# The mixer's SiLU by tanh, one unit at a time, with its product on VectorE

### What does this kernel compute?

```python
xBCzA = jnp.einsum('bld,ed->ble', input_, in_proj_w)      # (2, 2048, 2112)
xBC, z = xBCzA[..., :1536], xBCzA[..., 1536:2048]
y = causal_conv1d(xBC, conv1d_weight)                     # 4 taps per channel
xBC = jax.nn.silu(y + conv1d_bias)                        # 12 tiles of 128 channels
x, Bm, Cm = xBC[..., :512], xBC[..., 512:1024], xBC[..., 1024:]
y_ssm = ssd_chunk_scan(x, -dt, Bm, Cm, 128)               # 16 chunks, a state is carried
yf = y_ssm + D * x / dt
out = einsum('bld,ed->ble', yf * jax.nn.silu(z + z_bias), out_proj_w)   # 4 tiles of z
```

### Which lines change?

The weights of the convolution, its bias and the gate's bias are halved once (a new 128x64 tile, `halves`). The convolution and the gate's eviction then leave x/2 in place. For tiles 16 to 63, ScalarE writes tanh(x/2) to one of two new buffers, in unit tile - 16, and one unit later VectorE computes (tanh + 1) * x/2 in place. The first 12 tiles keep the SiLU, with scale 2; the gate's first group is as it was.

```diff
+        tanhs = b.sb("tanhs", [P, 2, GROUP])
+        halves = b.sb("halves", [P, 5 * CONV + 4])
...
-        conv_w = small[:, 0:4 * CONV].rearrange("p (t k) -> p t k", k=4)
-        conv_b, z_b = small[:, 4 * CONV:5 * CONV], small[:, 5 * CONV:5 * CONV + 4]
+        conv_w = halves[:, 0:4 * CONV].rearrange("p (t k) -> p t k", k=4)
+        conv_b, half_z_b = halves[:, 4 * CONV:5 * CONV], halves[:, 5 * CONV:5 * CONV + 4]
+        z_b = small[:, 5 * CONV:5 * CONV + 4]
...
         def silus_of(n):
-            if n < 0:
-                return {-8: (0, 2), -7: (2, 4), -6: (4, 7), -5: (7, 9), -4: (9, 12)}.get(n, (0, 0))
-            tile = n + AHEAD - 5
-            return (tile, tile + 4) if tile % 4 == 0 and tile < UNITS else (0, 0)
+            return {-8: (0, 2), -7: (2, 4), -6: (4, 7), -5: (7, 9), -4: (9, 12)}.get(n, (0, 0))
+        def half_of(tile):
+            g, j = tile // 16, tile % 16
+            return xbc[:, j, g % 2 * GROUP:(g % 2 + 1) * GROUP] if j < CONV else gate[:, g % 2, j - CONV]
...
                         nc.scalar.activation(gate[:, g % 2, z], projected, ACT.Identity,
-                                             bias=z_b[:, z:z + 1]).then_inc(gate_read, 1)
+                                             bias=half_z_b[:, z:z + 1], scale=0.5).then_inc(gate_read, 1)
...
                 for tile in range(*silus_of(n)):
+                    act.wait_ge(conv_read, tile + 1)
+                    nc.scalar.activation(half_of(tile), half_of(tile), ACT.Silu, scale=2.0).then_inc(final, 1)
+                if 0 <= n < UNITS - 16:
+                    tile = n + 16
                     g, j = tile // 16, tile % 16
                     if j < CONV:
                         act.wait_ge(conv_read, CONV * g + j + 1)
-                        at = g % 2 * GROUP
-                        half = xbc[:, j, at:at + GROUP]
                     else:
                         act.wait_ge(gate_read, 4 * g + j - CONV + 1)
-                        half = gate[:, g % 2, j - CONV]
-                    nc.scalar.activation(half, half, ACT.Silu).then_inc(final, 1)
+                    if n >= 2:
+                        act.wait_ge(final, finished(g, j - 1))
+                    nc.scalar.activation(tanhs[:, tile % 2], half_of(tile), ACT.Tanh).then_inc(tanh_ready, 1)
...
+            v.wait_ge(small_in, 16)
+            nc.vector.tensor_scalar(halves[:], small[:], 0.5, None, ALU.mult).then_inc(halves_ready, 1)
...
+                if 1 <= n < UNITS - 15:
+                    tile = n + 15
+                    v.wait_ge(tanh_ready, n)
+                    nc.vector.scalar_tensor_tensor(half_of(tile), tanhs[:, tile % 2], 1.0, half_of(tile), ALU.add, ALU.mult).then_inc(final, 1)
```

More of the change, by code:

```diff
@@ L161, in mixer_phase @@
          du_ready, bt_done, btok_ready, cb_done, cb_ready, off_done, st_done, state_ready, reset_ready, off_read,
-         y_ready, yt_done, gated, yg_hi_ready, yg_lo_ready, out_done, bn_done, stat_done, stage_done, stage_read, out_read, inverse_ready, d_ready, mags_ready, mags_done, limits_ready) = (b.sem(n) for n in (
+         y_ready, yt_done, gated, yg_hi_ready, yg_lo_ready, out_done, bn_done, stat_done, stage_done, stage_read, out_read, inverse_ready, halves_ready, tanh_ready, d_ready, mags_ready, mags_done, limits_ready) = (b.sem(n) for n in (
             "init x_hi_ready x_lo_ready proj_done begun conv_read gate_read wrapped taps final bias_set "
@@ L165, in mixer_phase @@
             "du_ready bt_done btok_ready cb_done cb_ready off_done st_done state_ready reset_ready off_read "
-            "y_ready yt_done gated yg_hi_ready yg_lo_ready out_done bn_done stat_done stage_done stage_read out_read inverse_ready d_ready mags_ready mags_done limits_ready").split())
+            "y_ready yt_done gated yg_hi_ready yg_lo_ready out_done bn_done stat_done stage_done stage_read out_read inverse_ready halves_ready tanh_ready d_ready mags_ready mags_done limits_ready").split())
         (w_step_in, masks_in, small_in, wo_in, rows_in, log_done, signs_ready, step_exp_done, one_plus_ready, back_ready, rest_of_e, ln_done,
@@ L620, in _ @@
             act.wait_ge(small_in, 16)
+            act.wait_ge(halves_ready, 1)
             act.wait_ge(init, 6)
@@ L869, in body @@
                         if g == 0:
-                            v.wait_ge(small_in, 16)
+                            v.wait_ge(halves_ready, 1)
                             nc.vector.tensor_copy(xbc[:, :, 0:SPILL], conv_b[:, :, None].broadcast_to([P, CONV, SPILL])).then_inc(bias_set, 1)
```

### Where does the old version spend its time?

How to read it: one execution, slowest core, us unless ns; L and a number is a source line. 1 busy time by engine, 2 the same in 40 slices (tenths; PEclk the granted TensorE clock), 3 DMA queues, 4 the chain that set the end, 5 groups by cost and what they waited for, 6 DMA issues and landing times. The chain is left out here.

```text
span 742.3 us, 14590 instructions; the slowest of 8 cores (724.8 to 742.3 us)
## 1 busy us (share of the span) xinstructions
PE 635.2 (86%) x5432; PEld 508.0 (68%) x5432; DVE 524.9 (71%) x1106; ACT 380.2 (51%) x659; POOL 333.0 (45%) x301
## 2 busy tenths in 40 slices
PE   5888899998999999989885499987997978698994
PEld 4766677666676766667664478876897766577883
DVE  3878888589875988563773588764998667645556
ACT  4685676777766777763541244431774501251220
POOL 4755756656564666554783220000554316212231
PEclk9999999999999999985996689998997999999998
DMA  8210100000000000040000500003241000000000
GB/s 238 95 28 6 33 14 13 14 13 6 13 14 13 14 13 7 12 140 13 14 20 1 187 1 0 1 1 112 96 141 59 2 2 1 2 1 1 1 0 29
DMA packets 32182, 25.44 MB, mean 34 GB/s; under 512 B 16248, under 2 KB 27828, under 8 KB 32112
## 3 DMA queue, kind: packets, MB, share of 16 engines
q1 hardware_dynamic: 30496, 22.90, 10.5%
q10 hardware_dynamic: 1616, 1.61, 0.7%
HBM read 23.18 MB, written 1.31 MB: 33 GB/s over the span
## 5 line engine op out<-in xcount | busy, mean ns | idle before, releaser
L797 POOL TENSOR_TENSOR mix_decay<-mix_decay,mix_cb 128x512 f32<-128x512 f32 x128 | 160.9, 1282 | 35.5 <-ACT mix_cb L656 22.5
L885 DVE SCALAR_TENSOR_TENSOR mix_xbc<-mix_ps_proj,keep_small,mix_xbc 128x512 f32<-128x512 f32 x144 | 107.8, 750 | 12.5 <-ACT mix_xbc L677 8.5
L608 ACT ACTIVATE mix_decay<-mix_ps_decay 128x1024 f32<-128x1024 f32 x64 | 65.8, 1028 | 51.4 <-PE mix_ps_decay L503 51.3
L975 DVE TENSOR_TENSOR mix_state<-mix_state,mix_sums 64x256 f32<-64x256 f32 x64 | 51.1, 798 | 24.0 <-PE mix_ps_off L522 23.0
L74 PE MATMUL mix_ps_proj<-keep_x_hi,keep_w_hi 128*128 128x512 f32 x120 | 57.1, 476 | 9.3 <-DVE mix_xbc L885 5.8
L368 PE MATMUL mix_ps_misc<-mix_decay,mix_x_blocks 128*32 128x128 f32 x1024 | 43.4, 289 | 15.5 <-POOL mix_decay L797 10.0
L677 ACT ACTIVATE mix_xbc<-mix_ps_proj,keep_small 128x512 f32<-128x512 f32 x48 | 37.3, 778 | 32.3 <-PE mix_ps_proj L76 32.3
L990 DVE TENSOR_TENSOR mix_y<-mix_y,mix_ps_diag 64x128 f32<-64x128 f32 x128 | 36.4, 284 | 21.7 <-PE mix_ps_diag L467 18.5
L75 PE MATMUL mix_ps_proj<-keep_x_lo,keep_w_hi 128*128 128x512 f32 x120 | 49.9, 416 | 0.0
L76 PE MATMUL mix_ps_proj<-keep_x_hi,keep_w_lo 128*128 128x512 f32 x120 | 49.9, 416 | 0.0
L2162 POOL TENSOR_TENSOR moe_h_lo<-moe_h,moe_h_hi 128x512 fp32r<-128x512 f32 (+1 forms) x20 | 22.3, 1123 | 59.2 <-ACT moe_h_hi L2138 59.2
(11 more groups left out here) (445 smaller groups left out, 1901.4 us busy)
## 6 DMA issues: line engine op xcount, KB each, us to landing
sum_gu_raw<-w_gate_up SPq DMA_DIRECT2D x8, 512.0 KB, 3.9
keep_mov<-parts_scratch SPq DMA_DIRECT2D x192, 4.0 KB
all_u<-x_groups SPq DMA_DIRECT2D x4, 512.0 KB, 11.4
mix_xbc<-w_proj SPq DMA_DIRECT2D x4, 512.0 KB, 12.3
mix_x_res<-x SPq DMA_DIRECT2D x16, 128.0 KB, 2.0
sum_d_raw<-w_down SPq DMA_DIRECT2D x8, 256.0 KB, 4.3
keep_stat<-parts_scratch SPq DMA_DIRECT2D x96, 8.0 KB
mix_xbc<-w1T SPq DMA_DIRECT2D x1, 768.0 KB, 5.1
```

Of the source, the lines that this page charges most:

```text
L608: nc.scalar.activation(decay[:, unit % 2], ps_decay[:], ACT.Exp).then_inc(exp_done, 1)
L797: mm = nc.gpsimd.tensor_tensor(d4[:, t], d4[:, t], cb[:, sc % 2, g:g + 1, :].broadcast_to([P, 8, Q]), ALU.mult)
L885: mm = nc.vector.scalar_tensor_tensor(to, ps_proj[:, tile % 2], conv_w[:, j, 3 - d:4 - d], to, ALU.mult, ALU.add)
L975: nc.vector.tensor_tensor(st, st, el.broadcast_to([64, 4, 8, HP]), ALU.mult).then_inc(state_ready, 1)
```

### How fast was the old version?

| what | value |
|---|---|
| median of 3 runs | 741.69 us (741.59 to 742.78) |
| the profiled execution's own time | 744.07 us |
| its span on the slowest core (core 4) | 742.3 us |
| spans of the 8 cores | 724.8 to 742.3 us |
| busy over the whole span, PE / DVE / ACT / POOL | 635.2 / 524.9 / 380.2 / 333.0 us |
| first and last SiLU of a convolution tile (L724) | 39.3 and 307.3 us |
| one SiLU of 128x512 (L724), median | 616 ns |

### What was predicted before the run?

TensorE bounds the kernel before, with VectorE expected to take over as the bound after the change. 17 us lost on VectorE's chunks less 8 us given back on TensorE gives +9, predicted as 750 us, range 734 to 767.

### Faster or slower?

The edit cost 3.4% of the run time.

The changed kernel takes 766.91 us (median of 4 runs, 765.21 to 769.20) against 741.64 us for the kernel before in the same comparison: a ratio of 1.0336, interval 1.0294 to 1.0378. It is 25 us slower. The spans of its cores are 750.5 to 767.4 us; the profiled execution took 769.2 us.

A forecast was written before the change was run, and what follows sets the result against it.

The forecast's parts named there:

- The step that failed: Sum over the mixer's 12 chunks: 17 us lost with VectorE as bound, 8 us given back on TensorE, net +9 us.
- TensorE sets the pace, VectorE is close behind.: Where tiles are made, 200 to 300 us: PE busy 91.5 us, DVE 79.6, so at most 8.5 us in 100 to win.
- VectorE takes over as the bound: In the chunks with the 48 products, DVE was expected to replace TensorE as bound, each chunk growing by about 1.4 us.
- ScalarE isn't the bound, 8 us are given back on TensorE.: Removing 31 us of ACT table loads and the SiLU pile shortens waits of DVE and PE; 8 us returned on PE.
- A product costs 0.65 + 0.35 = 1.0 us.: Each new VectorE product: 0.65 us plus 0.35 us waiting while POOL works, both operands in SBUF; 48 us in all.
- VectorE's idle time is nearly filled, a chunk grows by 1.4 us, 17 us lost.: Products add 4 us to each chunk of about 21 us, against 4.3 us of DVE idle time; 12 x 1.4 = 17 us.
- The direction: The whole kernel ends slower than before: chance 0.63, against 0.3 for faster and 0.07 for within 0.2%.

### Why was the prediction wrong?

The main cause of the 25 us: the 48 new products read both operands from SBUF and so take turns with GpSimd's instructions, and with that VectorE has more to do than its idle time can take. With ScalarE's side of the change and 48 VectorE sums of 0.68 us in the products' places that read one operand from SBUF and write one column, the kernel took 729.5 us; with 48 operations of the products' own kind, which read two and write 512 columns, 1.13 us each in the mean, 762.4 us. ScalarE did the same in both. In other places of the chunk, with nothing changed but one operand from PSUM to SBUF, the two kernels took 734.8 and 752.2 us.

The step that failed is the sum of 17 us lost on VectorE and 8 us given back on TensorE to +9. Measured apart, its terms are not far off: ScalarE's side alone gained 12.5 us (8 in the prediction), and operations of the products' kind on the kernel before, their result unused, cost 12 us (17 in the prediction). Together they came to a loss of 20 us, and with the real products 25. The credit and the cost do not add, and on the tanh rhythm the cost is 33 us. Step by step:

- "TensorE sets the pace, VectorE is close behind." Right for the kernel before: PE was busy 91.5 us in 100, DVE 79.6. That VectorE takes over as the bound was right for the change: from 100 to 200 us DVE was at 92.0 and PE at 86.3, at a clock of 1.00.
- "ScalarE isn't the bound, 8 us are given back on TensorE." With ScalarE's side alone, tanh in place and no product, the kernel took 729.6 us against 742.1 us, a gain of 12.5 us. But with the products' load on VectorE none of it remained: with 48 operations of the same kind in the products' places, the kernel with the batches took 754.9 us and the one with the tanh rhythm 762.4 us.
- "A product costs 0.65 + 0.35 = 1.0 us." The mechanism was right and its own time too (0.68 us unheld). The hold was taken from the state's multiplies, 0.35 us, and measured 0.48: the 48 products took 38.8 + 16.7 = 55.5 us, 1.16 us each. One product of 7.30 us makes the difference; the other 47 were held for 0.35 us in the mean.
- "VectorE's idle time is nearly filled, a chunk grows by 1.4 us, 17 us lost." This term was mis-sized by half: operations of the same kind in the same places cost 33 us (762.4 - 729.5). The sum let 31 of 48 us vanish in VectorE's idle time. Measured, the operations took 54 us with their holds and only 21 us of it vanished. One-operand sums of 32 us did vanish, but beside them the state's own multiplies took 8 us less (43.0 us in all against 51.2 us without the sums); beside the two-operand operations they took 52.0 us. GpSimd is held as well: its decay products rose from a mean of 1.283 us with ScalarE's side alone to 1.359 us in the change, 128 x 0.076 = 10 us on an engine that TensorE waits for; with products of 16 columns they didn't. And the products stood ahead of the state update, where TensorE waits: its wait for the state rose from 0.6 to 16.7 us from 60 to 330 us, and with the products put behind that update it was 5.6 us and the kernel took 757.8 us (the hold of 7.30 us was gone there too). It is one path of the loss: in other places of the chunk two-operand operations cost 22.5 us (752.2 against 729.6) with no such wait.
- The handover between the engines, not in the prediction, costs little: with products of 16 columns the kernel took 733.6 us, 4 us above the one with none; and the change took 766.9 us against 762.4 us for the same load without handover (5 us by the times, 8 by the ratios).
- The range, 734 to 767 us, held the time at its very edge, but the forecast of +8 us (750 against 741.7) is a third of the 25 us measured. The direction was right.

Over all runs the time follows VectorE's busy time once that is large. Up to 546 us of it in the whole kernel, those with the tanh rhythm took 729.5 to 734.8 us. At 567 us two kernels took 752.2 (tanh) and 754.9 us (batches), at 572.5 us one took 757.8, at 576 us two took 762.4 and 766.9. That fits VectorE as the bound, and with it that ScalarE's relief is worth nothing then. It is not isolated: GpSimd's busy time rose in the same runs, from 332 to 334 us to 344 to 348.

The Trainium skill, "SBUF — State Buffer", section "Who interferes with whom", has the rule behind the turns: a VectorE instruction with two SBUF inputs contends with a GpSimd instruction that reads SBUF, one with at most one such input outside the two-port modes does not. The runs agree: 1.03 us against 0.68 us for the same operation in the same places. The same section says that whoever issues first has the shared ports for the whole instruction and that the other is blocked. The usual product, which ended within GpSimd's run after 0.77 to 1.75 us, agrees. The product of 7.30 us does not: GpSimd instructions that started after it, at 74.74 and 77.06 us, ran ahead of it, so here the measurement goes against that rule.

That tanh needs no table load beside exp agrees with the Trainium skill, "ScalarE: Activation LUTs", section "Table sets: the hidden batching unit", which puts both in one set: from 90 to 420 us the changed kernel has no table load and the kernel before had 23.

Open: why the state's multiplies are held longer with the tanh rhythm than with the batches under the same load (812 against 696 ns), what of the 33 us is VectorE's fullness and what GpSimd's delay, since each run had both or neither, what the one hold of 7.30 us costs, and what part the lower clock of some stretches (0.91 from 200 to 300 us on the slowest core of the changed kernel, 0.98 before) has in the time of the slowest cores.

### What carries over to other kernels?

Before work is moved to VectorE, look at where its operands are and what GpSimd does in that stretch: with GpSimd busy for 60 us in 100, an operation with both operands in SBUF is not an operation of 0.68 us, and it slows GpSimd too. Idle time of an engine takes up added work only to a point: 32 us of one-operand sums on VectorE were to be had for nothing, and what the second operand added to them, 22 us on the operations and 9 us on the state's multiplies, cost 30 to 33 us. Test the two halves of a change apart and together: here a gain of 12.5 us (ScalarE's side) and a loss of 12 us (754.93 against 743.00 us, VectorE's load on the kernel before), each measured on its own, made a loss of 20 us together, and of 25 with the real products.

### What did the runs show of the hardware?

- VectorE operations with two SBUF operands and GpSimd's instructions take turns: of 29 products that started within GpSimd's work, 28 ended after 0.77 to 1.75 us, before GpSimd's run did, against 0.68 us for one that met no GpSimd work.
- A hold can last for a whole run of GpSimd instructions, also those that start later: 7.30 us for one product, with GpSimd busy until 79.56 us. Three other kernels with a two-operand operation in this place had one such hold (7.35, 7.34 and 6.80 us); its condition is not known.
- The hold differs little with the operation's size: products of 16 columns took 0.57 us in the mean and 0.16 at the least, products of 512 columns 1.16 and 0.68, so 0.41 against 0.48 us of hold.
- The hold showed on GpSimd only beside the larger operations: its decay products had a mean of 1.36 us beside two-operand operations of 512 columns and 1.28 us beside those of 16 columns or with an operand in PSUM.
